# S4D convolution with a linear layer and routed LoRA: another order of the prologue and of the first and last head

**Trace summary.** The page is one execution under the profiler, slowest core; times in us unless marked ns, Lnnn a source line. Parts: engine busy times, 40 slices in busy tenths (PEclk is TensorE's granted clock), DMA queues, the critical chain, the costliest instruction groups (busy, mean ns, idle before and its releaser), DMA issues.

```text
span 1215.7 us, 22609 instructions
## 1 busy us (share of the span) xinstructions
PE 1187.7 (98%) x6568; PEld 1144.5 (94%) x6568; DVE 793.8 (65%) x2401; ACT 646.4 (53%) x1556; POOL 541.4 (45%) x517
## 2 busy tenths in 40 slices
PE   5799999999999999999999999999999999999998
PEld 4689999999999999999999999999999999999998
DVE  7876666666666666666666666666666666666563
ACT  5654655555464654655455464654655455464450
POOL 1363633535354353534535354353534536354331
PEclk8799999999999999999999999999999999999999
DMA  7333333423323333333423323332332423323310
GB/s 255 126 97 104 119 100 103 135 84 119 121 80 119 121 99 100 121 101 99 136 89 112 121 87 112 121 103 96 123 105 92 138 91 108 121 92 107 122 40 35
DMA packets 65861, 132.27 MB, mean 109 GB/s; under 512 B 6576, under 2 KB 40112, under 8 KB 65840
## 3 DMA queue, kind: packets, MB, share of 16 engines
q1 hardware_dynamic: 65840, 132.01, 33.9%
HBM read 89.82 MB, written 42.17 MB: 109 GB/s over the span
## 4 chain that ended last, share of the span: by engine, by line
PE 94%; DVE 3%; ACT 1%; DMA 1%; issue 0%; SPq 0%; DVEq 0%
PE ps_base L1000 66%; PE ps_base L1012 7%; PE ps_y L986 7%; PE ps_y L993 6%; PE ps_u L976 6%; DVE w_lo L740 1%; DMA w_words<-in_w_all_dram 1%; PE ps_h L1007 1%; PE ps_h L968 1%; DVE u_lo L745 0%; DVE state L766 0%; ACT ps_y L530 0%; DVE small L669 0%; ACT ps_y L529 0%; ACT y_hi L551 0%
## 5 line engine op out<-in xcount | busy, mean ns | idle before, releaser
L1000 PE MATMUL ps_base<-w_hi,y_hi 128*128 128x384 f32 x1512 | 521.7, 345 | 0.0
L1000 PE MATMUL ps_base<-w_lo,y_hi 128*128 128x384 f32 x1512 | 511.9, 339 | 0.0
L1000 PE MATMUL ps_base<-w_hi,y_lo 128*128 128x384 f32 x1512 | 511.3, 338 | 0.0
L292 POOL TENSOR_TENSOR s_lo<-state,s_hi 128x512 fp32r<-128x512 f32 x127 | 164.3, 1294 | 282.7 <-ACT s_hi L535 280.4
L1000 PEld LDWEIGHTS ps_base<-w_hi,y_hi 128*128 128x128 f32 x1512 | 284.0, 188 | 4.6
L1000 PEld LDWEIGHTS ps_base<-w_lo,y_hi 128*128 128x128 f32 x1512 | 284.2, 188 | 0.0
L1000 PEld LDWEIGHTS ps_base<-w_hi,y_lo 128*128 128x128 f32 x1512 | 284.2, 188 | 0.0
L298 POOL TENSOR_TENSOR y_lo<-ym,y_hi 128x512 fp32r<-128x512 f32 x63 | 84.8, 1347 | 315.9 <-ACT y_hi L551 315.9
L766 DVE TENSOR_TENSOR state<-state,ps_y 128x128 f32<-128x128 f32 x384 | 110.3, 287 | 148.2 <-ACT ps_y L530 146.2
L529 ACT ACTIVATE ps_y<-state,tab 64x128 f32<-64x128 f32 x384 | 139.7, 364 | 104.5 <-DVE state L766 100.8
L551 ACT ACTIVATE y_hi<-ym 128x512 fp32r<-128x512 f32 x128 | 78.8, 633 | 147.2 <-DVE ym L771 147.2
(11 more groups left out here) (150 smaller groups left out, 1622.4 us busy)
## 6 DMA issues: line engine op xcount, KB each, us to landing
xt_slot<-in_xt_dram SPq DMA_DIRECT2D x64, 512.0 KB, 3.8
slots<-in_x_dram SPq DMA_DIRECT2D x64, 512.0 KB, 3.5
out_dram<-slots SPq DMA_DIRECT2D x63, 512.0 KB, 2.9
tab_dram<-comb SPq DMA_DIRECT2D x64, 129.5 KB, 2.5
toep<-k_dram SPq DMA_DIRECT2D x64, 128.0 KB, 3.2
tab<-tab_dram SPq DMA_DIRECT2D x63, 129.5 KB, 3.3
w_words<-in_w_all_dram SPq DMA_DIRECT2D x8, 580.0 KB, 9.7
b_words<-in_b_dram SPq DMA_DIRECT2D x1, 512.0 KB, 14.0
```

Source lines behind the costliest of these rows:

```text
L292: engine.tensor_tensor(s_lo[:, a:b, :], state[:, a:b, :], s_hi[:, a:b, :].bitcast(F32), ALU.subtract).then_inc(s_lo_ready, 1)
L1000: mm = pe.matmul(ps_base[s][:, 0:SEG[s + 1] - SEG[s]], y[:, j % 2, c, :], w[:, c, SEG[s]:SEG[s + 1]], start=(c == 0 and n == 0), stop=(c = ...
```

**Starting point.**

| what | value |
|---|---|
| profiled execution | 1217.46 us, span 1215.7 us |
| busy: PE, DVE, ACT, POOL | 1187.7, 793.8, 646.4, 541.4 us |
| chain that ended last | PE 94%, DVE 3%, ACT 1%, DMA 1% |
| DMA | 132.27 MB, mean 109 GB/s |
| PEclk, first slices of 40 | 8, 7, then 9 in all others |

**Reference program.**

```python
# x (128, 64, 1024): B=128 rows, H=64 heads, L=1024 positions; length (128,)
A = -exp(log_A_real) + 1j * A_imag                    # (64, 64)
dtA = A * exp(log_dt)[:, None]
Cs = C * (exp(dtA) - 1) / A
K = 2 * einsum('hn,hnl->hl', Cs, exp(dtA[:, :, None] * arange(L))).real
mask = arange(L) < length[:, None]
u = x * mask[:, None, :]
y = (causal convolution of u with K, by head) + u * D[:, None]
y = y * mask[:, None, :]                              # (128, 64, 1024)
# linear layer and LoRA over the last axis
base = y @ W_base.T + b_base
top-2 of y @ W_router.T -> softmax weights w (8 experts)
lora = einsum('ter,te,eor->to', y @ A_lora, w, B_lora) * 2   # rank 16
out = x + base + lora
```

**Change tried.** The prologue's order is changed on all engines. ScalarE does the first four products of the coefficients with the powers (`first_mults`) between head 0's cross terms, and its weight splits mostly stand behind head 0's output, between head 1's states. VectorE does head 0's low input part and the powers before the exponential steps, head 0's states inside the coefficient chain, and the masks in three wide operations instead of eight; the weights' low parts stand behind head 0's output. TensorE has more warming transposes, and head 1's input product right behind head 0's convolution. The tables go from `comb` to `tab` directly instead of through DRAM, for all groups, and the first head's bias is added by a DMA that accumulates. In the first head, B's low part is formed after head 2's input parts, the linear layer's last low products stand ahead of LoRA's rows, and those rows are split earlier. In the last head the last linear products stand ahead of LoRA's columns.

```diff
+            def load_tab(j):
+                odd, pair = j % 2, j // 2
+                for half in range(2):
+                    sp.dma_start(tab[N * half:N * (half + 1), j, 0:TROW - 1],
+                                 comb[N * odd:N * (odd + 1), half, pair, 0:TROW - 1]).then_inc(tab_loaded[j], 16)
...
             store_k(0)
-            sp.wait_ge(pad_stored, 16)
             sp.wait_ge(k_stored, 32)
             load_toep(0, 0)
-            store_tables(0)
+            sp.wait_ge(comb_ready, 1)
+            load_tab(1)
...
-            low_states(pool, 0, 1)
             low_f(pool, 1, 1)
             pool.wait_ge(bias_in, 16)
-            add_bias(0, 0, 16)
+            pool.wait_ge(x_loaded[0], 16)
             low_states(pool, 1, 0)
+
+            pool.dma_start(x_slot(0), bias_rows[:], accum_op=ALU.add).then_inc(first_biased, 16)
...
+            def first_mults(of_re, of_im):
+
+                for dst, half, q in ((term_a, 0, of_re), (term_b, 1, of_im)):
+                    for pair in range(GP):
+                        act.activation(dst[:, pair, :], comb[:, half, pair, 0:NPOS], ACT.Copy,
+                                       scale=cur[:, q, pair:pair + 1]).then_inc(mults_ready, 1)
...
-            weight_high(0)
-            weight_high(1)
...
-            weight_high(2)
+            weight_high(0)
             act.wait_ge(early_tab, 5)
             first_state(0)
             cross_terms(0, 0, 1)
-            weight_high(3)
             cross_terms(0, 0, 2)
+            act.wait_ge(cur_whole, 1)
+            first_mults(2, 3)
+            cross_terms(0, 0, 3)
+            act.wait_ge(tab_chain, 2)
+            first_mults(3, 4)
+            cross_terms(0, 0, 4)
             split_state(0, 0)
-            for c in range(3, NV):
-                cross_terms(0, 0, c)
-                if c == 4:
-                    act.wait_ge(tab_chain, TAB_STEPS - 1)
-                    for half in range(2):
-                        act.activation(tab[half * N:(half + 1) * N, 0, FCOL:FCOL + NPOS],
-                                       comb[0:N, half, 0, FCOL:FCOL + NPOS], ACT.Copy).then_inc(tab_loaded[0], 8)
-                    act.wait_ge(tab_loaded[0], 16)
-                    split_f(0)
+            act.wait_ge(tab_chain, 4)
+            for half in range(2):
+                act.activation(tab[half * N:(half + 1) * N, 0, FCOL:FCOL + NPOS],
+                               comb[0:N, half, 0, FCOL:FCOL + NPOS], ACT.Copy).then_inc(tab_loaded[0], 16)
+            act.wait_ge(tab_loaded[0], 32)
+            split_f(0)
+            cross_terms(0, 0, 5)
+            cross_terms(0, 0, 6)
             split_state(0, 1)
-            preload(ACT.Exp)
+            split_u(1, 1, 16)
+            act.wait_ge(tab_loaded[1], 32)
+            split_g(1)
+            split_f(1)
+            split_y(0, 0, 0)
+            split_y(0, 0, 1)
+            weight_high(1)
+            first_state(1)
+            for c in range(1, 3):
+                weight_high(2 * c)
+                cross_terms(1, 1, c)
+                weight_high(2 * c + 1)
+            weight_high(NC - 2)
+            weight_high(NC - 1)
+            split_state(1, 0)
+            act.wait_ge(b2_in, 16)
+            act.activation(b2_hi[:], b2_words[:], ACT.Copy, scale=SCALING).then_inc(b2_hi_ready, 1)
...
+            split_u(0, 0)
+            dve.wait_ge(lens_in, 16)
+            dve.tensor_copy(len_rowf[:], len_row[:]).then_inc(lens_ready, 1)
+            powers(dve, 0)
...
+            dve.wait_ge(early_tab, 5)
+            state_step(0, 0, 1)
             stt(coef[:, 2, :], s[1], 2.0, inv, ALU.mult, ALU.mult, 1)
             stt(coef[:, 3, :], s[4], 2.0, inv, ALU.mult, ALU.mult, 1)
             stt(coef[:, 4, :], s[1], -2.0, inv, ALU.mult, ALU.mult, 1)
             settle(0)
             dve.wait_ge(d_in, 16)
-            dve.tensor_copy(cur[:, 2:6, :], coef[:, 2:6, 0:GP]).then_inc(dve_chain, 1)
-            count[0] += 1
-            settle(0)
+            dve.tensor_copy(cur[:, 2:6, :], coef[:, 2:6, 0:GP]).then_inc(cur_whole, 1)
+            state_step(0, 0, 2)
+            dve.wait_ge(lens_ready, 1)
+            for c in (slice(0, HALF), slice(HALF, HALF + 2), slice(HALF + 2, NC)):
+                wide = [P, c.stop - c.start, P]
+                dve.tensor_tensor(mask_cols[:, c, :], len_rowf[:].unsqueeze(1).broadcast_to(wide),
+                                  chunk_pos[:, c].unsqueeze(2).broadcast_to(wide), ALU.is_gt).then_inc(masks_ready, 1)
+
+            dve.wait_ge(mults_ready, 2 * GP)
+            dve.wait_ge(cur_whole, 1)
+            dve.tensor_tensor(f_re, term_a[:], term_b[:], ALU.subtract).then_inc(tab_chain, 2)
+            dve.wait_ge(tab_chain, 2)
+            dve.tensor_tensor(comb[:, 0, :, FCOL], comb[:, 0, :, FCOL], cur[:, 5, :], ALU.add).then_inc(taps_ready, 1)
+            state_step(0, 0, 3)
+            split_k(0, k_bank0)
+            dve.wait_ge(mults_ready, 4 * GP)
+            dve.tensor_tensor(f_im, term_b[:], term_a[:], ALU.subtract).then_inc(tab_chain, 2)
+            dve.wait_ge(tab_chain, 4)
             dve.wait_ge(const_ready, 7)
-            tables(dve, 0)
-            split_k(0, k_bank0)
-            dve.wait_ge(lens_in, 16)
-            dve.tensor_copy(len_rowf[:], len_row[:]).then_inc(dve_chain, 1)
-            count[0] += 1
-            settle(0)
-            dve.wait_ge(early_tab, 5)
-            for c in range(1, NV):
+            own_power(dve, 0)
+            state_step(0, 0, 4)
+            low_states(dve, 0, 0)
+            for c in range(5, NV):
                 state_step(0, 0, c)
-                if c == 3:
-                    low_states(dve, 0, 0)
-                for k in range(2 * c - 2, min(2 * c, NC)):
-                    dve.tensor_scalar(mask_cols[:, k, :], len_rowf[:], chunk_pos[:, k:k + 1], None,
-                                      ALU.is_gt).then_inc(masks_ready, 1)
-            weight_low(0)
-            weight_low(1)
-            weight_low(2)
+            low_states(dve, 0, 1)
             split_u(1, 1)
-            dve.wait_ge(masks_ready, NC)
+            split_g(1)
+            dve.wait_ge(masks_ready, 3)
             mask_y(0, 0)
             mask_y(0, 1)
             low_y(dve, 0, 0, 0)
             low_y(dve, 0, 0, 1)
-            split_g(1)
-            for u in range(3, NC):
-                weight_low(u)
-            state_step(1, 1, 1)
-            state_step(1, 1, 2)
+            weight_low(0)
+            weight_low(1)
+            for c in range(1, 3):
+                state_step(1, 1, c)
+                weight_low(2 * c)
+                weight_low(2 * c + 1)
+            weight_low(NC - 2)
+            weight_low(NC - 1)
...
                     mask_y(i + 1, 0)
+                    if first:
+                        split_hw(i)
                     mask_y(i + 1, 1)
...
+            keep_warm(8)
             turn_g(0, 0, 16)
+            keep_warm(4)
             input_product(0, 0)
+            keep_warm(12)
 
             pe.wait_ge(taps_ready, 1)
             pe.matmul(k_bank0, parity[:, 0:2], comb[:, 0, :, FCOL:FCOL + P], start=True, stop=True).then_inc(k_summed, 1)
             keep_warm(WARM)
+            turn_g(1, 1, 16)
             pe.wait_ge(k_ready, 2)
             pe.wait_ge(toep_loaded[0], 16)
             conv(0, 0, 0)
             conv(0, 0, 1)
+            input_product(1, 1)
+            turn_g(2, 2, 16)
+            keep_warm(6)
 
             def head(i, j, t=None):
...
                     first_linear(((y_hi, w_lo),), 0, range(NC))
+                    keep_warm(16, ps_y[1])
                     next_products()
+                    first_linear(((y_hi, w_lo),), 1, range(NC))
...
+                    else:
+                        linear(j, 1, range(HALF + 2, NC))
                 pe.wait_ge(hwt_lo_ready, i + 1)
                 if j == 1 and t is not None:
                     sum_k(t + 1)
                 lora(2)
                 lora(0)
-                if first:
-                    first_linear(((y_hi, w_lo),), 1, range(NC))
-                else:
+                if not first and not last:
                     linear(j, 1, range(HALF + 2, NC))
```

More of the change, by code:

```diff
@@ L170, in s4d_lora_ffn @@
         lens_in = sem("lens_in")
+        lens_ready = sem("lens_ready")
+        mults_ready = sem("mults_ready")
         bias_in = sem("bias_in")
@@ L198, in s4d_lora_ffn @@
         early_tab = sem("early_tab")
+        cur_whole = sem("cur_whole")
         tab_chain = sem("tab_chain")
         comb_ready = sem("comb_ready")
-        tab_stored = sem("tab_stored")
         k_summed = sem("k_summed")
@@ L211, in s4d_lora_ffn @@
         x_biased = sem("x_biased")
+        first_biased = sem("first_biased")
         u_hi_ready = sem("u_hi_ready")
@@ L253, in powers @@
             if not isinstance(g, int) or g > 0:
-                engine.wait_ge(tab_stored, 64 * g)
+                engine.wait_ge(tab_loaded[UNROLL - 1], 32 * g)
                 if not isinstance(g, int) or g > 1:
```

(110 more changed lines are left out.)

14 lines of the change are left out of this document (removed).

**Outcome.** Change in run time: -0.46%.

The kernel with the change took 1211.86 us (median of six runs, 1210.22 to 1213.58) against 1217.38 us before: ratio 0.9954, 95% interval 0.9944 to 0.9965, or 5.5 us less. The profiled execution took 1211.83 us, with a span of 1210.1 us instead of 1215.7.

The account below looks back on a forecast made before the run. TensorE was taken to set the pace from head 1 on, leaving head 1's start and the tail to move: 1217.18 - 1.7 (head 1's late states) - 0.8 (last head) = 1214.7 us, range 1211.8 to 1217.3.

Parts of the forecast that it names:

- the tail: Last head: the middle part's six products fill the 0.69 us wait for LoRA's low part; 0.8 us gained.
- what sets the time: From head 1 on TensorE sets the pace, busy 1120.4 us at full clock, unchanged; only head 1's start and tail move.
- how much earlier the masked output comes: Prologue, head 0: earlier release and a convolution at full clock instead of 0.50 bring the masked output some 3 us earlier.
- the convolution's release: Prologue, head 0: the tap sums should release the convolution at about 31.2 us, 1.4 us earlier.
- that little of the lead survives: Behind head 0's masks: eight weight low parts, two state steps take about 15 us; head 1's late states 1.7 us earlier.
- LoRA and the first output sum: Ahead of head 1: LoRA's 1.96 us wait goes, the output sum is awaited; head 1 starts 1.4 us earlier, perhaps 2.
- The strongest way to a slower kernel: Weights' high parts leave gaps in first products, clock falls: some 3 us more than the gain, 1218.5 us; slower 0.11.

**Why the prediction had the direction right and the size wrong.**

The main cause, outright: the change brings head 0's masked output 6.07 us earlier (32.98 instead of 39.05 us), and all of it, with 0.6 us more, arrives at the start of head 1 (6.67 us: 62.94 instead of 69.61), behind which TensorE has no wait that could absorb it until the last head. With 1.5 us given back to a half clock in head 1 and 0.4 us won in the tail that makes 5.6 us of span; the median went from 1217.38 to 1211.86 us, and 1214.7 had been forecast.

**Right: what sets the time.** The steady heads, bound by TensorE, were to stay as they are, and only the start of head 1 and the tail to move. Past head 1's first products a head takes 18.21 us in both traces.

**Wrong: how much earlier the masked output comes.** The prediction put the convolution's release at 31.2 us, by the tap sums, and the masked output some 3 us earlier. (Its own terms make more: 1.4 us of release and a convolution at the full clock, which is 2.28 us shorter, are 3.7.) The convolution began at 29.40, and the output ended 6.07 us earlier. What TensorE waited for last was not the tap sums but the second head's table, 0.27 us, as that head's transpose now stands ahead of the convolution; the high states were written by 28.91. The parts:

| part of the 6.07 us | us | shown by |
|---|---|---|
| convolution released earlier, by head 0's states and taps formed earlier | 2.28 | with that chain alone put back and the clock kept up it began at 31.68, and the output ended at 35.26 |
| released earlier, as ScalarE splits no weights ahead of the exponentials | 0.93 | the rest of 32.61 - 29.40; VectorE's powers at 13.56 instead of 14.50 us; read from traces, not tried alone |
| convolution at the full clock, 2.86 instead of 5.14 us | 2.28 | without the 36 warming transposes it took 5.16 |
| output 0.72 instead of 1.30 us behind the convolution's end | 0.58 | VectorE masks the first half while the convolution runs; read from traces |

The third and fourth parts exist only because VectorE is free when the convolution ends. In the old kernel 32 more transposes brought the convolution to the full clock and to its end 2.3 us earlier, and the kernel took 1217.58 us, no less than before, because VectorE stood in the weights' low parts and in head 1's input until 37.75 us. Putting the weights' splits behind the masks is what cashes the clock.

**Wrong: that little of the lead survives.** This was the step that failed most. The prediction had eight low parts of the weights and two state steps take about 15 us, from 36.2 to 51, and head 1's late high states come 1.7 us earlier. They took 12.28 us, from 34.29 to 46.57, and the late high states, which release head 1's convolution, came 6.44 us earlier. Of the 4.7 us between, 1.9 stand at the start of the low parts, 2.5 in their length and 0.3 behind them. The 15 us fit the mean of five low parts of before: 8.67 / 5 = 1.73 us, eight times, and 1.3 us for the steps. That mean hides one low part of 3.54 us, which stood beside GpSimd's add of the bias; the median of the eight is 1.36. The change hands that add to a DMA and so removes the collision. Put back on GpSimd in the new kernel, the add met the output's two low parts, which took 3.71 instead of 1.48 us, and the late states came 2.20 us later. The time was 1214.00 instead of 1211.86 us, though these 2.1 us agree in part by chance: 1.26 us of half clock in head 1's convolution came on top, and 1.53 us came back in head 1. Handed to the DMA in the old kernel alone, the add left head 1 to start 2.2 us earlier in the trace (67.40 instead of 69.61), though the ratio of times, 0.9984 to 1.0003, doesn't settle it. So the prediction had both in view, VectorE's 8.67 us and the change of the bias add, and didn't put them together.

The Trainium skill, "SBUF — State Buffer", section "Who interferes with whom", says that VectorE with two inputs in SBUF and a GpSimd instruction that reads SBUF exclude each other for a whole instruction. The trace with the add back on GpSimd agrees: its 2.41 us lengthen VectorE's pair by 2.23 us.

In all runs with the new order and the bias by DMA, head 1's late states follow the masked output by 18.42 to 18.44 us, whatever had delayed the output. It was 18.79 us in the old order. Eight low parts and two state steps now take 12.28 us where five low parts took 8.67 with the collision in them: 3.61 us more. The states behind them take 4.83 instead of 8.61 us, 3.78 less: two of the steps, about 1.3 us, have moved forward between the low parts, and VectorE no longer waits for ScalarE there, which had cost 1.81 us in one wait and 0.50 in another. That is why the lead passes whole. A smaller collision is left: one low part takes 2.18 us, beside GpSimd's low part of head 1's early states.

**Right in kind: LoRA and the first output sum.** That the LoRA wait of 1.96 us would fall and head 1 wait for the first output sum instead came so: 0.69 us, and then 2.40 us. From the late states to head 1 it is 11.54 instead of 11.77 us. The new order of B's low part, LoRA's rows and the last low products, with head 1's convolution at the full clock (2.86 us instead of 4.40, which was in part at half clock), is thus worth 0.2 us; it was not tried alone. In the new order this stretch hangs on the clock: in the two runs in which that convolution ran in part at half clock, without the warming and with the add on GpSimd, it took 12.80 us.

**Half right: the clock.** The strongest way to a slower kernel, gaps in the first products that let the clock fall there, didn't come (the 1218.5 us forecast for it are 1217.18 - 1.7 + 3, so 1.3 us net, and not a cost of 3 us more than the gain, as it was put): waits for weights were there (0.43 and 0.55 us for ScalarE, 1.16 for VectorE), but the clock was 1.00 from 28 to 64 us. It fell later, in head 1, 1.1 us after the 2.40 us wait, to 0.51 for 3.44 us, and made the first 48 products 1.53 us longer (10.21 instead of 8.68). With 20 transposes in that wait the clock stayed at 1.00 and the kernel took 1210.37 us.

**Half right: the tail.** 0.8 us were forecast. The wait of 0.69 us went and the products end 0.98 us sooner after the transpose, but 0.54 us are given back, nearly all of it between the last output sum and the end of the span (3.04 instead of 2.51 us), where the three output stores now follow each other more closely: 0.44 us. That the stores are the reason was not tried.

Left open: the tables' direct way from `comb` to `tab` was not tried by itself. It gates the second head's transpose, which waited 0.27 us for it, and behind which the convolution stands. Nor was it settled when the clock falls in head 1: after the same 1.78 us of work in 4.9 us it fell in one kernel and stayed up in another.

**What to carry to other kernels.**

Follow a lead to the next engine that must take it up: a faster clock or an earlier release counts only from the moment at which that engine is free, so put work with slack behind the critical operation, not ahead of it. Size an operation by its median and look at the longest instance by itself: here a maximum of 3.54 us over a median of 1.36 came from a collision, and a change that moves the other party frees more than its own work. And where an improvement opens a new idle stretch ahead of a dense stage, look at the granted clock behind it: here it took back 1.5 of 6.7 us.

**What the runs showed of the hardware.**

- With the first bias added by GpSimd in the new kernel, its tensor_tensor of 2.41 us stretched two VectorE subtractions of 128x512 with both inputs in SBUF from 1.48 to 3.71 us: not shared, but held for nearly the whole add.
- The clock after a thin stretch is not the same from kernel to kernel. With TensorE busy for 1.78 us in 4.87 (clock 1.00) it fell to 0.51 soon after dense work had begun again. With 1.78 us in 4.86 it stayed at 1.00. In two others the convolution of head 1 ran in part at half clock and head 1 itself at the full one. The runs of the kernel after spread over 3.4 us (four of the six within 0.13), the four with the gap filled over 0.7 us.
- A bias of 512 KB added by a DMA that accumulates in SBUF landed 4.7 us after its issue, took 1.02 us on GpSimd, and delayed nothing that the trace shows.
